# Sums of the second half's values in place of products with ones, and another order of pieces and first tiles

### What does this kernel compute?

```python
Q = jnp.einsum('bshd,hde->bshe', xh, Wh)
K = jnp.einsum('bshd,hde->bshe', kh, Wh)
V = jnp.einsum('bshd,hde->bshe', vh, Wh)
scores = jnp.einsum('bshe,bthe->bhst', Q, K) / jnp.sqrt(jnp.float32(hd))
Dn = _decay_masks(h, s)
masked = scores * Dn[None, :, :, :]
A = jnp.maximum(jnp.abs(masked.sum(axis=0)), 1.0)
O = jnp.einsum('hst,bthe->bshe', A, V).reshape(b, s, dim)
Y = (O - mu) / jnp.sqrt(var + GN_EPS) * gn_gamma + gn_beta
W = jax.nn.relu(x @ wg_w)
return W * Y @ wo_w
```

### What does the change do?

The 128 context positions of each second half are summed by VectorE (`sum_positions`), the sums of all eight sequences are multiplied with the head weights in one short product ("C") ahead of the last chunk's scores, and the result is split into a high and a low part (rows 0 to 7 and 32 to 39 of `sums`). In `mix` of an even tile one product of `select` (a column that picks a sequence's two rows, spread over 128 columns) with `sums` stands for the four products with ones. Contexts 2 and 3 are loaded after the sums that read their place. In the first chunk all four turns come first, the values of tiles 0 and 1 follow the queries, the first context is loaded whole behind tile 3, `wh` and `wg` are loaded later. The pieces 11 to 13 are taken by ScalarE after step 7 in place of step 5. The bank of odd tiles' mixing and that of the turned rows change places.

```diff
--- before.py
+++ after.py
@@ -83,7 +83,7 @@
 PIECE_AT = {2: (8,), 5: (9,), 8: (10,), 11: (11,), 14: (12,), 16: (13,), 17: (14,), 18: (15,), 19: (16,)}
 
 BY_VECTOR = 9
-TURNS = {2: range(0, 3), 3: range(3, 6), 4: range(6, 9), 5: range(9, 14), 8: range(14, NP)}
+TURNS = {2: range(0, 3), 3: range(3, 6), 4: range(6, 9), 5: range(9, 11), 7: range(11, 14), 8: range(14, NP)}
 
 TURNED_FROM, TURNED_TO = 5, FIRST + ROUTED + 1
 
@@ -128,6 +129,9 @@
 CHUNK = 4 * P
 CHUNKS = N // CHUNK
 XL = 8
+SUMS = 64
+
+SUM_AT = {(0, 3): (0,), (1, 3): (1, 2), (2, 1): (3,)}
 
 
 def high_piece(nc, keep, act, n):
@@ -194,6 +198,11 @@
     gamma = sb("gamma", [P, D], AT_B + 61952)
     beta = sb("beta", [P, D], AT_B + 64000)
 
+
+    ctx_sums = sb("ctx_sums", [P, HEADS, B], AT_B + 68096)
+    sums = sb("sums", [P, D], AT_B + 66048, F32R)
+    select = sb("select", [P, B], AT_SEL, F32R)
+
     ZT = [sb("ZT_hi", [P, 2, KD, P], AT_Z, F32R), sb("ZT_lo", [P, 2, KD, P], AT_Z + 4096, F32R)]
     QT = sb("QT", [P, HEADS, CHUNK], AT_Z)
     Y = sb("Y", [P, D], AT_Y)
@@ -219,11 +228,11 @@
         return places[:, ROWS + 1:PLACES, :] if c % 2 == 0 else places[:, 0:ROWS, :]
 
     S_bank, ring = banks[0:4], banks[4:8]
-    O_bank, zT_bank, wo_bank, xn_bank, logit_bank = banks[3:5], banks[0:2], (banks[2], banks[6]), banks[5], banks[7]
+    O_bank, zT_bank, wo_bank, xn_bank, logit_bank = (banks[3], banks[5]), banks[0:2], (banks[2], banks[6]), banks[4], banks[7]
 
     x_land = [sem(f"x_land{q}") for q in range(XL)]
     x_again = [sem(f"x_again{q}") for q in range(ROWS)]
-    ctx_in, first_half = [sem(f"ctx_in{q}") for q in range(2)], sem("first_half")
+    ctx_in = [sem(f"ctx_in{q}") for q in range(2)]
     whT_in, wh_in, mask_in, wg_in, wo_in = sem("whT_in"), sem("wh_in"), sem("mask_in"), sem("wg_in"), sem("wo_in")
     gb_in, wr_in, gate_in, ident_in = sem("gb_in"), sem("wr_in"), sem("gate_in"), sem("ident_in")
     pad_zero, ones_set = sem("pad_zero"), sem("ones_set")
@@ -237,20 +246,22 @@
     xn2_ready, xn2_turned, xn2T_ready = sem("xn2_ready"), sem("xn2_turned"), keep["xn2T_ready"]
     xn2_out, pads_set = keep["xn2_out"], keep["pads_set"]
     first_in, first_done = sem("first_in"), sem("first_done")
+    ctx_summed, sums_hi, sums_zero, select_ready = (sem("ctx_summed"), sem("sums_hi"), sem("sums_zero"),
+                                                   sem("select_ready"))
     logits_done = keep["logits_done"]
 
 
-    plan = [("T", 0), ("V", 0), ("T", 1), ("T", 2), ("T", 3), ("V", 1)]
+    plan = [("T", i) for i in range(4)]
     for c in range(CHUNKS):
         plan += [("Q", c, h) for h in range(HEADS)]
-        plan += [("V", 2), ("V", 3)] if c == 0 else []
+        plan += [("V", i) for i in range(4)] if c == 0 else [("C",)] if c + 1 == CHUNKS else []
         for j in range(4):
             plan += [("T", 4 * c + 4 + j)] if c + 1 < CHUNKS else []
             plan += [("W", 4 * c + j)]
             plan += [("V", 4 * c + 4 + j)] if c + 1 < CHUNKS else []
     fill = {item: r for r, item in enumerate(plan)}
     by_act = {item: n + 1 for n, item in enumerate(x for x in plan if x[0] in "QW")}
-    by_dve = {item: n + 1 for n, item in enumerate(x for x in plan if x[0] in "TV")}
+    by_dve = {item: n + 1 for n, item in enumerate(x for x in plan if x[0] in "TVC")}
 
 
     turns = list(range(TILES))
@@ -281,6 +292,7 @@
         def load_ctx(c):
             if c >= 2:
                 sp.wait_ge(s_done, HEADS * (c - 1))
+                sp.wait_ge(ctx_summed, c - 1)
             sp.dma_start(ctxT(c), io["ctxT"].rearrange("(h p) n -> p h n", p=P)[:, :, c * CHUNK:(c + 1) * CHUNK]
                          ).then_inc(ctx_in[c % 2], 16)
 
@@ -303,12 +315,12 @@
         for i in range(4):
             load_x(i)
 
-        for half, done in ((0, first_half), (1, ctx_in[0])):
-            sp.dma_start(ctxT(0)[:, :, half * S:(half + 1) * S],
-                         io["ctxT"].rearrange("(h p) n -> p h n", p=P)[:, :, half * S:(half + 1) * S]).then_inc(done, 16)
-        sp.dma_start(wg_raw, io["wg"].rearrange("(k p) n -> p k n", p=P)).then_inc(wg_in, 16)
+        sp.wait_ge(x_land[3], 16)
+        load_ctx(0)
+        sp.dma_start(wh[:, :, :], io["wh"]).then_inc(wh_in, 16)
         for i in range(4, XL):
             load_x(i)
+        sp.dma_start(wg_raw, io["wg"].rearrange("(k p) n -> p k n", p=P)).then_inc(wg_in, 16)
         load_ctx(1)
         sp.dma_start(wo_raw, io["wo"].rearrange("(k p) n -> p k n", p=P)).then_inc(wo_in, 16)
         sp.dma_start(mask[:, :, :], io["mask"]).then_inc(mask_in, 16)
@@ -330,6 +342,7 @@
         load_ctx(3)
 
         sp.wait_ge(s_done, HEADS * 3)
+        sp.wait_ge(ctx_summed, CHUNKS)
         for piece in range(EARLY):
             load_first(piece)
         for i in range(ROWS):
@@ -348,6 +361,10 @@
         nc.gpsimd.memset(zeros[:, :], 0.0).then_inc(pad_zero, 1)
         nc.gpsimd.memset(ones[:, :], 1.0).then_inc(ones_set, 1)
         nc.gpsimd.memset(neg_half[:, :], -0.5).then_inc(ones_set, 1)
+        nc.gpsimd.memset(sums[:, :].bitcast(F32), 0.0).then_inc(sums_zero, 1)
+        pool.wait_ge(ident_in, 16)
+        nc.gpsimd.tensor_tensor(select[0:SUMS, :], ident[0:SUMS, 0:B], ident[0:SUMS, SUMS // 2:SUMS // 2 + B],
+                                ALU.add).then_inc(select_ready, 1)
         pool.wait_ge(ones_set, 2)
         for n, slot in enumerate(turns):
             if slot < TILES:
@@ -369,7 +386,6 @@
     def scalar(act):
         act.dma_start(ident[:, :], io["ident"]).then_inc(ident_in, 16)
         act.dma_start(whT[:, :, :], io["whT"]).then_inc(whT_in, 16)
-        act.dma_start(wh[:, :, :], io["wh"]).then_inc(wh_in, 16)
 
         def normalise(i):
             act.wait_ge(bias_ready, i + 1)
@@ -395,10 +411,10 @@
             for k in range(KD):
                 nc.scalar.activation(high[:, k, :], whole[:, k, :], ACT.Copy).then_inc(w_hi, 1)
 
+        normalise(0)
         act.wait_ge(ww_done, HEADS)
         nc.scalar.activation(wwT[0][:, :, :], S_bank[0][:, :].rearrange("p (h d) -> p h d", h=HEADS),
                              ACT.Copy).then_inc(ww_hi, 1)
-        normalise(0)
         normalise(1)
         turned_high(0)
         normalise(2)
@@ -419,6 +435,10 @@
                 weights_high(wo[0], wo_raw)
                 act.wait_ge(gate_in, 32)
                 nc.scalar.activation(keep["tanh"][:, :], keep["gates"][:, :], ACT.Tanh).then_inc(keep["gates_ready"], 1)
+            if c + 1 == CHUNKS:
+                act.wait_ge(fill_done, fill[("C",)] + 1)
+                act.wait_ge(sums_zero, 1)
+                nc.scalar.activation(sums[0:B, :], bank_of(("C",))[0:B, :], ACT.Copy).then_inc(sums_hi, 1)
             if c + 1 < CHUNKS:
                 for j in range(4):
                     normalise(4 * c + 4 + j)
@@ -479,10 +499,7 @@
 
         def values(i):
             c = i // 4
-            if i < 2:
-                pe.wait_ge(first_half, 16)
-            else:
-                pe.wait_ge(ctx_in[c % 2], 16 * (c // 2 + 1))
+            pe.wait_ge(ctx_in[c % 2], 16 * (c // 2 + 1))
             for h in range(HEADS):
                 last = nc.tensor.matmul(bank_of(("V", i))[:, h * HD:(h + 1) * HD], ctxT(c)[:, h, columns(i)], wh[:, h, :],
                                         start=True, stop=True)
@@ -517,12 +534,16 @@
                 pe.wait_ge(*taken(plan[fill[item] - 4]))
 
         def mix(i):
+
+            if i % 2 == 0:
+                nc.tensor.matmul(O_bank[0][:, :], select[0:SUMS, i // 2:i // 2 + 1].to_broadcast([SUMS, P]),
+                                 sums[0:SUMS, :], start=True, stop=False, skip_group_check=True)
             for h in range(HEADS):
-                for tc in range(2):
-                    s0 = (i % 2) * P
-                    weights = AT[:, h, s0:s0 + P] if tc == 0 else AT[:, h, S:S + P] if i % 2 else ones[:, :]
+                for tc in range(1 + i % 2):
+                    weights = AT[:, h, tc * P + (i % 2) * P:tc * P + (i % 2) * P + P]
                     last = nc.tensor.matmul(O_bank[i % 2][:, h * HD:(h + 1) * HD], weights,
-                                            V[:, 2 * (i // 2) + tc, h * HD:(h + 1) * HD], start=(tc == 0), stop=(tc == 1))
+                                            V[:, 2 * (i // 2) + tc, h * HD:(h + 1) * HD], start=(i % 2 == 1 and tc == 0),
+                                            stop=(tc == i % 2), skip_group_check=True)
             last.then_inc(o_done, 1)
 
         def keep_busy(times):
@@ -538,23 +559,25 @@
                              stop=True).then_inc(ww_done, 1)
         keep_busy(7)
         pe.wait_ge(ident_in, 16)
-        turn_xn(0)
-        pe.wait_ge(wh_in, 16)
-        values(0)
-        for i in range(1, 4):
-            bank_free(("T", i))
+        for i in range(4):
             turn_xn(i)
-        bank_free(("V", 1))
-        values(1)
         pe.wait_ge(ww_ready, 1)
         for c in range(CHUNKS):
             for h in range(HEADS):
                 bank_free(("Q", c, h))
```

(34 more changed lines are left out.)

### What did one profiled run look like?

The page is one execution under the profiler, slowest core; times in us unless marked ns, Lnnn a source line. Parts: engine busy times, 40 slices in busy tenths (PEclk is TensorE's granted clock), DMA queues, the critical chain, the costliest instruction groups (busy, mean ns, idle before and its releaser), DMA issues.

```text
span 842.0 us, 14656 instructions
## 1 busy us (share of the span) xinstructions
PE 831.3 (99%) x4226; PEld 730.1 (87%) x4226; DVE 660.6 (78%) x1484; ACT 260.1 (31%) x585; POOL 384.4 (46%) x472
## 2 busy tenths in 40 slices
PE   8999999999999899999999999999999999999998
PEld 7888888998888788888888888888888888888887
DVE  5453688887585788888888888888888889888885
ACT  5354423324523323222222222222222222222221
POOL 2211013232015639896771949596293690003470
PEclk9999999999999999999999999999999999999999
DMA  9992313322529835655451636455163341114483
GB/s 349 381 358 63 116 56 103 123 88 76 150 66 319 305 112 131 185 152 156 124 173 50 184 113 181 128 148 160 52 195 100 105 130 51 51 51 124 134 295 123
DMA packets 89336, 125.53 MB, mean 149 GB/s; under 512 B 10432, under 2 KB 41280, under 8 KB 89280
## 3 DMA queue, kind: packets, MB, share of 16 engines
q1 hardware_dynamic: 43840, 78.52, 30.6%
q10 hardware_dynamic: 40320, 29.44, 10.9%
q0 software_dynamic: 5120, 16.78, 5.8%
HBM read 87.48 MB, written 37.22 MB: 148 GB/s over the span
## 4 chain that ended last, share of the span: by engine, by line
PE 95%; DVE 3%; ACT 1%; issue 0%; POOL 0%; DVEq 0%; ACTq 0%; POOLq 0%
PE bank L164 48%; PE bank L1065 23%; PE bank L605 5%; PE bank L501 4%; PE pair L524 4%; PE bank L1068 2%; PE bank L510 1%; PE pair L501 1%; PE bank L627 1%; PE bank L487 1%; PE bank L494 1%; PE bank L614 1%; PE bank L591 1%; PE pair L1053 1%; PE pair L531 1%; DVE stats L650 1%
## 5 line engine op out<-in xcount | busy, mean ns | idle before, releaser
L164 PE MATMUL bank<-w,xT_hi 128*128 (+2 forms) x1320 | 299.4, 368 | 0.0
L1157 DVE STREAM_TRANSPOSE pair<-hid 32x192 f32<-32x192 f32 x720 | 280.0, 389 | 9.1
L164 PEld LDWEIGHTS bank<-w,xT_hi 128*128 128x128 f32 x1320 | 248.8, 188 | 23.8
L890 POOL TENSOR_TENSOR w<-places,w 128x512 fp32r<-128x512 f32 (+1 forms) x136 | 173.2, 1276 | 0.7
L1065 PE MATMUL bank<-w,hT_hi 128*128 (+1 forms) x540 | 170.3, 396 | 0.0
L164 PE MATMUL bank<-w,xT_lo 128*128 (+2 forms) x660 | 164.7, 371 | 0.1
L1000 ACT ACTIVATE hid<-bank 128x228 f32<-128x228 f32 x165 | 59.7, 362 | 313.4 <-DVE pair L1157 159.5
L164 PEld LDWEIGHTS bank<-w,xT_lo 128*128 128x128 f32 x660 | 123.4, 188 | 15.1 <-DVE xT_lo L1164 0.3
L880 POOL CAST w<-places 128x512 fp32r<-128x512 f32 (+1 forms) x128 | 76.4, 604 | 107.9 <-POOLq L926 107.6
L1065 PEld LDWEIGHTS bank<-w,hT_hi 128*128 128x128 f32 x540 | 102.1, 189 | 22.3
L1149 DVE TENSOR_TENSOR hid<-hid,bank 128x228 f32<-128x228 f32 x165 | 62.8, 382 | 68.3 <-ACT hid L1000 68.1
(11 more groups left out here) (177 smaller groups left out, 940.2 us busy)
## 6 DMA issues: line engine op xcount, KB each, us to landing
places<-in_w_up SPq DMA_DIRECT2D x100, 256.0 KB, 3.1
places<-in_w_down SPq DMA_DIRECT2D x60, 256.0 KB, 3.1
slot_rows<-zeros SPq DMA_DIRECT2D x13, 768.0 KB, 11.0
xg<-slot_rows ACTq DMA_DIRECT2D x156, 64.0 KB, 2.3
routed_rows<-out_sb ACTq DMA_DIRECT2D x39, 256.0 KB, 2.6
x_landing<-in_x SPq DMA_DIRECT2D x16, 256.0 KB, 8.5
places<-in_x SPq DMA_DIRECT2D x16, 256.0 KB, 2.9
xn_rows<-xn SPq DMA_DIRECT2D x16, 256.0 KB, 2.1
```

What stands on the lines that cost most here:

```text
L164: mm = nc.tensor.matmul(keep["banks"][c][:, 0:n], xT[a][:, k, :], moving, start=(g == 0 and k == 0), stop=(g == 2 and k == KD - 1))
L890: nc.gpsimd.tensor_tensor(part(keep, 1, version % 2, piece - 1), raw(keep, n), part(keep, 0, version % 2, piece - 1).bitcast(F32), ALU.sub ...
L1157: last = nc.vector.transpose(hturn[b * Q:(b + 1) * Q, :, a * Q:(a + 1) * Q], hid[a * Q:(a + 1) * Q, HT:].rearrange("p (k n) -> p k n", n=P ...
```

### What were the times without the change?

| | before |
|---|---|
| time, median of 3 runs | 844.2 us (842.9 to 845.3) |
| profiled execution, time | 843.82 us |
| profiled execution, span | 842.0 us |
| TensorE busy | 831.3 us (99%) |
| VectorE busy | 660.6 us (78%) |
| ScalarE busy | 260.1 us (31%) |
| GpSimd busy | 384.4 us (46%) |
| chain of waits, TensorE's share | 95% |

### Did it help?

Run time stayed within half a per cent, down by 0.33%.

The changed kernel takes 841.22 us (median of eight, 838.87 to 841.99), the kernel before 844.15 us in the same comparison (841.93 to 845.3): a ratio of 0.9967, 95% interval 0.9954 to 0.9980. That is 2.9 us less, where 5.4 us less was forecast. The two profiled spans differ by the same amount: 842.0 and 839.1 us.

The account below looks back on a forecast made before the run. TensorE, busy for 99% of the span, was taken as the bound. 844.2 - 4.6 (mixing) + 0.9 (sums) + 1.6 (first chunk) - 3.9 (weight pieces) = 838.2, raised for waits to 838.8 us; range 836.0 to 842.0.

Parts of the forecast that it names:

- The wait of ScalarE for a weight piece: Feed-forward part: taking pieces 11 to 13 two steps later removes TensorE's 2.22 us wait and lower clock, 3.9 us less.
- The mixing loop: Mixing stage: fewer passes on even tiles save 0.68 us each, 5.4 us in all, of which 4.6 us is kept.
- takes 8 passes (0.93 us) and adds one of 0.25: Mixing of each of 8 even tiles: eight passes replaced by one short product, 0.68 us less per tile.
- The 0.8 us set aside for VectorE: Mixing stage: weight pieces bunch on some tiles despite VectorE's 13.6 us slack, so 4.6 of 5.4 us is kept.
- The first chunk: First chunk: values 0 and 1, 0.9 us of passes each, no longer fill TensorE's waits; 1.6 us added.
- while the turns still run at ScalarE's pace: First chunk: turns stay at ScalarE's pace while values 0 and 1 move behind the queries; reason for adding 1.6 us.
- The sums ahead of the last scores: Before the last scores: the sums need 8 short passes on TensorE, 0.9 us more.
- The later contexts: Context loads, which now also wait for the sums, should still land before their use; late arrival was a slower case.
- the 0.6 us that had been given back for waits: Whole kernel: allowance for waits that may reappear, moving the sum from 838.2 to 838.8 us.

### Why the forecast of 5.4 us became 2.9 us

The forecast was 838.8 us, within 836.0 to 842.0; measured were 841.22 against 844.15. Direction and range held, the size forecast was nearly twice what came. The main cause of the gain is the order of the weight pieces on ScalarE (4.06 us by the traces, 3.4 us by the times of that line alone). Two terms of the sum were mis-sized, and both lie on TensorE: the mixing loop gave 2.0 us less than forecast and the first chunk cost 1.1 us more.

- **The wait of ScalarE for a weight piece: right, and the main cause of the gain.** In the kernel before, ScalarE stood idle for 5.62 us in front of a piece of the next expert's weights, its activations came late, TensorE waited 2.22 us and then ran at a granted clock of 0.58 (290 to 294 us). The forecast took 3.9 us for taking three pieces two steps later. From the start of feed-forward step 6 to that of step 7 it is 15.23 us before and 11.17 after, 4.06 us less, and the kernel before with this one line changed took 840.44 us beside 843.82. The 5.62 us are not the delay: in the changed kernel ScalarE is idle for 5.04 us at the same place, waiting for VectorE. The delay is that of the activations behind the pieces, which began 7.64 us after the start of step 6 (279.74 to 287.38) and now begin 4.44 us after it (280.94 to 285.38), 3.2 us earlier.

- **The mixing loop: right in its place, wrong in its size.** The step that failed was "takes 8 passes (0.93 us) and adds one of 0.25", 5.4 us in all of which 4.6 would stay. The loop gave 2.64 us. The added product was too cheap in the forecast. It works on 64 rows among products of 128, and in the changed kernel the next weight load starts only after it: 0.42 us for the product, 0.99 in place of 0.89 us for the eight passes behind it, and 0.08 us ahead of it. With the same product over 128 rows, zeros in the added ones, the loop was 1.95 us shorter and the kernel took 839.24 us; the loop then gives 4.6 us against the kernel before (89.94 to 85.35 us), the number of the forecast. The 0.8 us set aside for VectorE, on which weight pieces bunch at some tiles, were right there: a later pair of tiles gains 0.67 us, tiles 4 and 5 gain 0.03, as TensorE waits for rows that VectorE took up late. In the changed kernel this wait is only 0.2 us. The Trainium skill, page "TensorEngine Tiling (Array Packing)", section "Key Properties", says that changing the tiling mode drains TensorE, and that page counts 64 rows as another mode than 128. The traces agree as far as they show it: the next load does not run under the product at 64 rows and does so at 128. That the engine drains in between is not shown beyond this.

- **The first chunk: the direction right, the price 2.7 us in place of 1.6.** The step that failed was to count only the passes of the two values that moved behind the queries, "while the turns still run at ScalarE's pace". The turns did run at that pace (two of TensorE's three waits there end with ScalarE). But without the values TensorE was busy for only 0.49 us of the 2 us before the queries, and after that its granted clock was 0.50 and then 0.82, so that the first seven query products took about 0.43 us each in place of 0.23: 7 x 0.20 = 1.4 us. The rest, 1.3 us, is passes and waits. With useless products in those waits the clock stayed at 1.00, the scores started 1.65 us later than before, close to the forecast's 1.6, and the kernel took 840.19 us; with the first chunk as before it took 838.90. The Trainium skill, page "TensorE: Matmul & The Clock Gate", section "What's actually happening", says that the lower clock is the default and activity releases it; the trace agrees, with 0.50 behind the idle stretch and 1.00 where the stretch was filled.

- **The sums ahead of the last scores: the passes right, 0.3 us beside them missed.** Forecast 0.9 us, the eight short passes took 0.97 (95.38 to 96.35 us), and from the first chunk's scores to the mixing it is 1.22 us more than before. The four reductions on VectorE take 1.21 us each, and delay nothing on TensorE. The later contexts landed in time: TensorE has no wait for a DMA in the changed kernel.

Summed by the measured starts: +2.70 for the first chunk, +1.22 from there to the mixing, -2.64 for the loop, -4.06 for the piece, and -0.04 for the rest: -2.82 us. The measured outcome is thus the gain of an unrelated line, 4.06 us, with the sums' own net gain of some 1.4 us, cut by a first chunk that lost 2.7 us. The two sizes missed, 1.1 us at the start and 2.0 us in the loop (4.6 forecast), make 3.1 us; the 0.6 us that had been given back for waits made up part of that by luck: behind the first chunk the changed kernel's trace shows only some 0.2 us of new waits.

### What carries over to other kernels?

Work that stands between two short waits of TensorE is more than its own passes: here it also kept the clock up, so before it is moved away, read how busy the stretch will be without it. A single product of 64 rows among products of 128 cost more here than a full one; padded with zero rows it held TensorE for 0.31 us in place of 0.42, and the passes behind it took 0.1 us less. On an engine that works in order, place what waits for a transfer so late that it has landed: three splits taken two steps later were worth 3.4 us of an 844 us kernel. And read a wait by what it delays, not by its length.

### What did the hardware show that was not expected?

- Half the rows made neither part of the sums' product much cheaper. The weight load took 182 ns for 64 rows and 192 ns for 128, the product of 512 columns 494 and 475 ns. The Trainium skill, page "TensorE: Matmul & The Clock Gate", section "LDWEIGHTS (loading the stationary operand)", says that the time of a load goes by columns and not by rows; the trace agrees to within 10 ns.
- How long the lower clock lasts differs between executions with the same wait. After 1.5 us of waiting, seven of twelve query products were slow in the profiled execution of the changed kernel, and all twelve in that with the sums over 128 rows. The eight executions of the changed kernel fall by their mean clock: 838.87 us at 1.000, 840.97 to 841.53 at 0.998, 841.89 and 841.99 at 0.996. With the waits filled, all five executions had 1.000 and lay within 1.0 us. Only one execution of each kernel was profiled, so where the others lost clock is not shown.
- A wait of this length is not always followed by the lower clock. In the kernel before, TensorE waited 2.22 us in the feed-forward part and then had a clock of 0.58 over 4 us; with the sums over 128 rows it waited 2.09 us at the same place, busy for 2.34 of 4 us (288 to 292 us), and the clock stayed at 1.00.
- Two differently caused waits sit in the same step of the feed-forward part, where the DMA engines move some 400 GB/s. With the piece out of the way, one execution of the five profiled without it still waited 2.1 us there, for the rows of the next tile. How often that happens was not measured.
